# A fused vision tower layer: queries projected before keys in each strip

### Which function is being tuned?

```python
qkv = xt @ w1.T + b1                      # 256 -> 3 x 256, per token
Q, K, V = (qkv[..., 0], qkv[..., 1], qkv[..., 2])   # 8 heads of 32, windows of 16 tokens
wei = einsum('bhijpe,bhijqe->bhijpq', Q, K) / scale + pos_emb[...]  # + shift masks
attn = softmax(wei, axis=-1)
out = einsum('bhijpq,bhijqe->bhijpe', attn, V)
h = out @ w2.T + b2
# then: class token, h + linear_attention(layernorm(h)), h + ffn(layernorm(h)) on the top half of the tokens
```

### Which lines change?

Queries take the first place in a step and bank `P_QV`, keys the second place and bank `P_K`; values stay third. ScalarE's two bias steps change places with them, and the waits of TensorE on the two banks follow.

```diff
@@ ScalarE, first place, then second place
-                        at(act, "k_ps", F)
+                        at(act, "q_ps", F)
...
-                            ins = nc.scalar.activation(klin[:, e, m, :], P_QV[:, m * STEP:(m + 1) * STEP], ACT.Identity,
-                                                       bias=b1c[:, 2 + m:3 + m], scale=ISC)
-                        ins.then_inc(S["k_lin"], 1)
+                            ins = nc.scalar.activation(qlin[:, e, m, :], P_QV[:, m * STEP:(m + 1) * STEP], ACT.Identity,
+                                                       bias=b1c[:, m:m + 1])
+                        ins.then_inc(S["qb"], 1)
...
-                        at(act, "q_ps", F)
+                        at(act, "k_ps", F)
...
-                            ins = nc.scalar.activation(qlin[:, e, m, :], P_K[:, m * STEP:(m + 1) * STEP], ACT.Identity,
-                                                       bias=b1c[:, m:m + 1])
-                        ins.then_inc(S["qb"], 1)
+                            ins = nc.scalar.activation(klin[:, e, m, :], P_K[:, m * STEP:(m + 1) * STEP], ACT.Identity,
+                                                       bias=b1c[:, 2 + m:3 + m], scale=ISC)
+                        ins.then_inc(S["k_lin"], 1)
@@ TensorE
-                        project(e, 2, P_QV, "k_ps")
+                        project(e, 0, P_QV, "q_ps")
...
-                        at(pe, "qb", F - 1)
-                        project(e, 0, P_K, "q_ps")
+                        at(pe, "k_lin", F - 1)
+                        project(e, 2, P_K, "k_ps")
...
-                        at(pe, "k_lin", F)
+                        at(pe, "qb", F)
                         project(e, 4, P_QV, "v_ps")
...
-                            at(pe, "qb", F)
+                            at(pe, "k_lin", F)
```

### Where does the old version spend its time?

How to read it: one execution, slowest core, us unless ns; L and a number is a source line. 1 busy time by engine, 2 the same in 40 slices (tenths; PEclk the granted TensorE clock), 3 DMA queues, 4 the chain that set the end, 5 groups by cost and what they waited for, 6 DMA issues and landing times. The chain is left out here.

```text
span 4728.0 us, 129831 instructions
## 1 busy us (share of the span) xinstructions
PE 4129.0 (87%) x46573; PEld 3931.7 (83%) x46797; DVE 3488.6 (74%) x10519; ACT 2630.3 (56%) x6598; POOL 2090.5 (44%) x3261
## 2 busy tenths in 40 slices
PE   5999999989999999989989989973119999999999
PEld 5988888888898888888888889872119999999998
DVE  5677878777787787878878878774486666666665
ACT  2567777776777777767767777764002222222222
POOL 1134445444454444444545445445004555555554
PEclk9999999999999999999999999995559999999999
DMA  2234445344444444544444444432002222222222
GB/s 66 60 62 84 86 80 94 75 81 83 81 92 81 84 86 81 90 76 83 88 78 90 82 83 93 80 68 61 18 23 41 44 44 44 44 44 44 44 44 39
DMA packets 326023, 321.75 MB, mean 68 GB/s; under 512 B 104916, under 2 KB 318584, under 8 KB 325240
## 3 DMA queue, kind: packets, MB, share of 16 engines
q1 hardware_dynamic: 234136, 212.30, 24.7%
q0 software_dynamic: 37616, 51.37, 6.7%
q10 hardware_dynamic: 53760, 51.39, 3.9%
HBM read 83.43 MB, written 128.89 MB: 45 GB/s over the span
## 5 line engine op out<-in xcount | busy, mean ns | idle before, releaser
L70 PE MATMUL bank<-xph,aw1h 128*128 128x224 f32 x2688 | 783.2, 291 | 7.7 <-POOL xpl L480 6.5
L1425 ACT ACTIVATE hT<-p_h,b 128x256 f32<-128x256 f32 x784 | 328.7, 471 | 824.4 <-PE p_h L72 823.9
L71 PE MATMUL bank<-xpl,aw1h 128*128 128x224 f32 x2688 | 746.5, 278 | 0.6 <-issue 0.6
L72 PE MATMUL bank<-xph,aw1l 128*128 128x224 f32 x2688 | 745.4, 277 | 0.0
L480 POOL TENSOR_TENSOR xpl<-xw,xph 128x448 fp32r<-128x448 f32 x225 | 288.5, 1282 | 885.4 <-ACT xph L532 828.8
L70 PEld LDWEIGHTS bank<-xph,aw1h 128*128 128x128 f32 x2688 | 522.8, 195 | 10.9 <-POOL xpl L480 6.7
L494 POOL TENSOR_TENSOR h<-ou,s 112x512 f32<-112x512 f32 x224 | 286.9, 1281 | 544.1 <-DVE qs L893 472.8
L71 PEld LDWEIGHTS bank<-xpl,aw1h 128*128 128x128 f32 x2688 | 523.7, 195 | 2.7 <-issue 2.3
L72 PEld LDWEIGHTS bank<-xph,aw1l 128*128 128x128 f32 x2688 | 523.7, 195 | 0.0
L70 PE MATMUL p_h<-xh,w1h 128*128 128x256 f32 x1568 | 445.5, 284 | 4.6 <-DVE xl L63 4.6
L70 PE MATMUL p_y<-w2h,hth 128*128 128x256 f32 x1568 | 448.6, 286 | 0.0
(11 more groups left out here) (282 smaller groups left out, 14296.1 us busy)
## 6 DMA issues: line engine op xcount, KB each, us to landing
xw<-in_xw SPq DMA_DIRECT2D x225, 224.0 KB
kblk<-klin SPq DMA_DIRECT2D x896, 56.0 KB
vblk<-vlin SPq DMA_DIRECT2D x896, 56.0 KB, 2.0
x_scratch<-x SPq DMA_DIRECT2D x224, 224.0 KB
out_h<-bs ACTq DMA_DIRECT2D x224, 224.0 KB
w_scratch<-wsv SPq DMA_DIRECT2D x224, 0.9 KB
xg<-x_scratch,ix POOLq DMA_INDIRECT x196, 2.8
out_h<-ym,ix POOLq DMA_INDIRECT x196, 3.9
```

Of the source, the lines that this page charges most:

```text
L70: nc.tensor.matmul(out, sh, mh, start=start, stop=False)
L71: nc.tensor.matmul(out, sh, ml, start=False, stop=False)
L72: return nc.tensor.matmul(out, sl, mh, start=False, stop=stop)
L1425: ins = nc.scalar.activation(hT[:, hb, :], P_H[n][:, m * 256:(m + 1) * 256], ACT.Gelu_apprx_tanh, bias=b1[:, hb:hb + 1])
```

### How fast was the old version?

| | |
|---|---|
| median of 3 runs | 4754.27 us (4725.28 to 4763.56) |
| the profiled execution's own time | 4729.79 us |
| its span | 4728.0 us |
| TensorE matmul busy | 4129.0 us (87%) |
| VectorE busy | 3488.6 us (74%) |
| ScalarE busy | 2630.3 us (56%) |
| matmul busy from 60 to 3150 us (strips) | 2855.59 us of 3090.00, granted clock 0.99 |
| DMA share in that stretch | 0.43, 82 GB/s |

### What was expected?

The prediction took TensorE to set the pace in the strip loop, about 12.5 us a period. It counted 0.6 to 0.7 us for half of 224 strips, about 75 us, giving 4825 us, range 4750 to 4910 us.

### Faster or slower?

The edit cost 0.69% of the run time.

| | before | after |
|---|---|---|
| median of 20 runs each, same chip | 4728.64 us | 4764.58 us |
| range | 4713.37 to 4763.56 | 4730.17 to 4791.48 |
| ratio (95% interval) | | 1.0069 (1.0052 to 1.0085) |
| span of the profiled execution | 4728.0 us | 4728.3 us |

0.0069 of 4728.64 us is 33 us. The two profiled executions do not show it in their spans: the one of after is the fastest of its 20 runs. In them the scores of all strips take from 61.1 to 3147.5 us before and from 63.6 to 3165.7 us after, 16 us more, and what follows the strips happened to be shorter. The waits inside the strips say more than the span.

A forecast was written before the change was run, and what follows sets the result against it.

The forecast's parts named there:

- unrecorded wait at the scores: TensorE's wait without a record at the scores, 17.4 us in 29 strips, read as the block-diagonal keys landing.
- the landing: From the end of issue of the key copies to the scores' first load, about 2.9 us, read from one strip.
- 0.44 us a strip: At the attention-weights copy behind the scores: a stall at the scores covers that wait, giving back 0.44 us per strip.
- held-up strips: Strips whose key copies are slow in issue: 4.66 + 2.9 = 7.6 us, missing by up to 2.4 us, about 1.9 more.
- 7.1 us of room: Time TensorE needs from keys ready to the next scores, about 7.1 us before the change, 1.95 us less after.
- the 1.95 us: Delay of the keys when their bias step moves to the queries' place: ready at about 10.23 instead of 8.28 us.
- quick strips: Strips whose key copies issue quickly: 2.41 + 2.9 = 5.3 us, just breaking even with 1.95 us less room.
- its 75 us: Forecast slowdown of the whole kernel: 0.6 to 0.7 us for half of 224 strips, about 75 us.
- further drained queue: At the issue of the key copies: later issues meet a queue further drained, so part comes back; no separate size given.
- The rival: Held-up issues end when the load before them has drained, whatever their start; time stays about 4755 us; within 1%: 0.32.
- nothing is gained there: Queries come earlier by 1.95 us, but the scores need both and queries have no copy behind them: no gain.

### Why the direction was right and the size twice too large

**The main cause.** The keys are ready 1.94 us later in each strip, so their copies onto the block diagonal start later, and TensorE waits for them at the scores: 122.0 us in 105 strips instead of 16.4 us in 28. Shown by holding back the key copies alone, with queries and keys in their old order on TensorE and ScalarE: that made 1.0064 (1.004 to 1.0087) of the kernel before, against 1.0062 (1.0043 to 1.008) for the whole change on the same chip, and 109.8 us of that wait. With the copies held back in the same way and the scores reading the keys of the strip before, the time was 66 us lower. The place of the projections and the banks themselves have no cost that these intervals show.

**Right: which wait ends last.** The prediction read the unrecorded wait at the scores as the landing of the keys. When the scores read the keys of the strip before, the wait disappeared in both orders, and the time fell by 0.5 to 0.7% of the kernel before with keys first and by 1.2 to 1.6% with queries first.

**Right: part comes back behind the stall.** The prediction counted 0.44 us a strip, 98 us over all strips, as what the wait for the attention weights could give back. That wait fell by 75 us (150.6 to 75.2). With the attention reading the weights of the strip before, so that this wait did not exist, queries first cost 57 us, against 33 and 29 us with it.

**Wrong: the size of the stall.** The prediction had the held-up strips lose "about 1.9 us more than before" in half of 224 strips, about 210 us. The stall was 106 us, half of that. The term at fault is the landing, set at 2.9 us after the end of issue from one strip that had waited. With it the held-up strips, 7.6 us of copies against 7.1 us of room, had no margin left before the change, and all of the 1.95 us had to be lost. In the 71 held-up strips that waited afterwards the landing was 1.44 us in the middle and 2.48 us at most. So before the change, by the same landing, a held-up strip needed 4.56 + 1.44 = 6.0 us of its 6.71 us and had 0.7 us to spare. After it, 4.11 + 1.44 = 5.5 us stood against 4.78 us, and such a strip lost about 0.8 us. The margin that the prediction had not seen took 0.7 us off its 1.9 us, and shorter issue another 0.45 us.

The quick strips were to "just break even". By the same landing they had 3.9 us of copies against 4.8 us of room, and 95 of 122 did not wait; the other 27 landed late, 3.3 us after the end of issue in the middle, and lost 39 us.

The terms of the prediction also do not add up to its 75 us. 1.9 less 0.44 leaves about 1.5 us a strip, and the step down to "0.6 to 0.7 us" was left to the further drained queue without a figure; the runs show 0.45 us for it. So the 75 us came nearer to the result than its own terms lead, and that much is luck. The rival, that held-up issues end with the load before them whatever their start, holds for these 0.45 of 1.94 us and no further.

With the measured stall and the measured return the same sum gives 106 - 75 = 30 us, where 33 us were measured. It is less good in the other traces: 91 - 75 = 16 us against 29 for the change on a second chip, 93 - 69 = 25 us against 30 for the later copies alone. The time, 4764.58 us, lies inside the stated range, but the likeliest outcome named, slower by over 1% with 0.62, did not come.

**Missed: "nothing is gained there".** The prediction put the earlier queries at nothing. When the scores read the keys of the strip before, so that no fresh key is waited for, queries first was 40 and 39 us faster than keys first on two chips. The wait for the attention weights was 27 and 42 us shorter there, with no stall to cover it, so part of the 75 us by which it fell in the change need not be covering. TensorE also spent 31 and 27 us less of the strips at a granted clock of 1.2 GHz.

How much of the net result this explains is not settled. By ratios to the kernel before, the wait for fresh keys costs 1.0062 / 0.9881 = 1.018 or 1.0062 / 0.9836 = 1.023 queries first, and 1 / 0.9952 or 1 / 0.9926, 1.005 or 1.007, keys first. The difference, 1.3 to 1.6% or 64 to 73 us, less the gain of some 35 to 40 us, leaves the measured 30. These ratios are of several chips. On one chip, with only the key copies held back, the wait for fresh keys cost 66 us or 1.4% (4714.35 against 4648.36 us); less the 0.5 to 0.7% of keys first that is 0.7 to 0.9%, and little gain is needed to come to the measured 0.6%.

**Still open.** Why the weights' wait shrinks when the copies start later. The wait goes with the copies' time rather than with the order of the projections (125.0 us with the copies held back and the old order), but the time of that kernel, 0.9919 of the kernel before, does not separate from keys first with early copies (0.9926 and 0.9952).

### What carries over to other kernels?

Of operands made in turn, make first the one with the longer way to its consumer: here the keys have a bias step, four issues and a landing behind them, the queries only the bias step. Put a price on a lost margin from the spread of the margin over all strips, not from one strip that happened to wait, since a stalled strip tells of the slow landings. Look also for a transfer of the same size whose landing the profile does record: here the copies of the values, 2.0 us from issue to landing, could have corrected the 2.9 us after the end of issue beforehand. And take from the price what the next wait in line gives back, and look also for waits that change because the transfers moved in time.

### What did the runs show of the hardware?

Where the key copies were held up in issue, a stalled scores' load began 1.44 us after the end of issue in the middle of 71 strips. The issue of one copy takes 0.6 us where it is quick (2.41 us for four), so it is about 2.0 us from the start of such an issue to the consumer. The copies of the values, of the same size and on the same queue, have recorded landings for half of them, and the profile of the kernel before gives 2.0 us from issue to landing in the middle:

```profile
vblk<-vlin SPq DMA_DIRECT2D x896, 56.0 KB, 2.0
```

The Trainium skill, page "DMA: Bandwidth & Descriptors", section "Anatomy of one DMA", gives a fixed part of about 2.0 us for a transfer, fitted on another path, that of GpSimd; the trace agrees in size for these strips. It is not a bound: 27 strips with quick issue waited until 3.3 us after the end of issue in the middle, and up to 5.2 us. Why the same four issues take 2.41 us in one strip and 4.82 us in another is not shown.

With early key copies the profile shows ScalarE waiting for a releaser, the instruction that ends a wait, which it cannot name ("remote") at its two bias steps; here the kernel before, 60 to 3150 us:

```profile
ACT qlin L610 <- remote: 18.9, 7, 4.0
ACT klin L592 <- remote: 15.5, 7, 2.7
```

and the kernel after:

```profile
ACT qlin L592 <- remote: 8.3, 3, 2.9
```

Over all of ScalarE's instructions these waits sum to 61.4 us before (29 waits, 4.0 us the longest). In the other kernels with keys first and early copies they sum to 56.8 and 60.6 us with the scores reading the keys of the strip before (older keys below), and to 54.7 us with the attention reading the weights of the strip before (older weights). With later copies they are fewer: 24.0 and 16.0 us for the change in its two traces, 15.6 us with the copies alone held back and 26.0 us with older keys as well, 35.1 and 31.9 us queries first with older keys, 43.8 us queries first with older weights.

They come ahead of much of the weights' wait that went. With older keys, 24.6 and 30.0 us of that wait of TensorE, keys first, stood within 8 us behind such a wait of ScalarE, and 2.1 and 2.6 us queries first; that is 22 of the 27 us and 27 of the 42 us by which it differs. This is an agreement in time: no run isolated what delays the signal, or what it costs.
